# Attention scores of two graph layers: from a pair-sum matmul per unit to key terms spread once per layer

## The chip, the cores and the metric

The kernel runs on one core of a Trainium2 chip. The metric is the device time of one launch in microseconds (us). A core has five engines with queues of their own: TensorE (PE; its weight loads are listed as PEld), VectorE (DVE), ScalarE (ACT), GpSimd (POOL) and SyncE (SP), which here only issues DMAs. They run in order and wait for each other by semaphores that the kernel sets and waits on by hand.

## The reference, cut to what matters

Four graphs (batch elements) of 256 nodes each go through two graph-attention layers and then a transformer block (attention with 16 query and 4 key heads, then a mixture of 8 experts). Only the graph layers are touched by the change:

```python
feat = jnp.einsum('nf,hfo->hno', x, W)
attn_self = jnp.einsum('hno,ho->hn', feat, a_self)
attn_neigh = jnp.einsum('hno,ho->hn', feat, a_neigh)
e = attn_self[:, :, None] + attn_neigh[:, None, :]
e = jax.nn.leaky_relu(e, LRELU_ALPHA)              # 0.2
e = e + MASK_VAL * (1.0 - adj)[None, :, :]         # -1e10
alpha = jax.nn.softmax(e, axis=-1)
out = jnp.einsum('hnm,hmo->hno', alpha, feat) + b[:, None, :]
...
return jax.nn.elu(out)
```

There are H = 8 heads with 32 outputs each; `adj` is the layer-normed input `x` (256 x 256). The query node n has the "self" term, the key node m the "neigh" term. A softmax over m doesn't change when a term that depends on n alone is added to its row.

## The kernel before

Nodes are split in T = 2 tiles of 128 (queries on the partitions). A **unit** is one query tile with two heads: 128 x 2 x 256 scores, so 512 columns. A layer has NU = 8 units, k = 0 to 7, with `t, hp = divmod(k, 4)`: units 0 to 3 are the four head pairs of tile 0, units 4 to 7 those of tile 1.

The order of all work is written out by hand in STEPS = 48 steps. In each step every engine first does `gat(b, a)`, the graph work of that step, and then the work of the transformer block. The program is: the 48 graph steps of batch element 0 alone (the prologue); then a loop of three rounds, each with the 48 steps of the graph layers of element b + 1 woven into the block of element b; then the block of the last element alone. Where the graph work lies is set by step tables:

```python
TERMS_AT = (1, 22)
PARTS_AT = (2, 24)
PAIRS_AT = (3, 26)
UNIT_AT = ((5, 6, 7, 8, 9, 10, 11, 12), (28, 29, 30, 31, 32, 33, 34, 35))
SCORE_LAG, TRANS_LAG, PV_LAG = 1, 4, 5
```

So the first layer's units share their steps with the projection `qkv` and the turning of queries and keys (QKV_AT steps 1 to 11, n = 0 to 11; `turn` from step 6), and the second layer's with the output projection (`oproj`, eight parts in steps 24 to 31), the second norm and the experts.

What a layer does before, line by line. L400 (PE) makes the self and neigh terms. DVE splits both into three bf16 parts (L877 to L881), PE transposes the parts (L408), DVE copies them out (`partsT`, 48 rows, L884) and makes `pair_l` (L886), whose rows hold the self parts and ones. In step PAIRS_AT, ACT makes `pair_r` for heads 0 to 3 (L618) and POOL for heads 4 to 7 (L727): neigh parts and ones. L414 computes the features into the PSUM bank `zb`, and ACT copies them out (L613).

Per unit, before: at its step PE makes one bf16 matmul, 48 x 512, of `pair_l` and `pair_r` (L424), which leaves self + neigh of all pairs in `zb`; ACT copies it negated to SBUF (`zs`, L625); DVE takes the leaky relu of the negative (`lr`, L895, one instruction of 512 columns). A step later DVE adds the mask and takes the row's minimum in two instructions of 256 (L904, into `tt`, a ring of 3), and POOL turns that into score minus maximum (L735, two instructions). Four steps after the first, PE transposes `tt` (L432, bank `tb`), ACT takes the exponential (`gpT`, L630), and a step later PE multiplies by the features (L443, bank `ob`). `zb` is one bank: its users (L414 and each L424) wait by `z_free` until ACT has copied it.

Of the block, the lines that the prediction speaks of: L509 (`qkv` matmuls), L647 and L648 (ACT: raw copy and square), L963 and L966 (DVE: rope product and sum of squares), L775 (POOL: rope product), L715 to L761 (POOL: Newton steps of the norm), L979 and L984 (DVE: keys), L994 (DVE: row maximum of the block's scores), L666 (ACT: their exponential), L565 (`oproj` and `down` matmuls), L1014 to L1021, L1077, L1078, L1080 (DVE: residual and second norm), L1025 (DVE: copy of the transposed normed rows), L463 (PE: experts). Setup on DVE: L1137, L1138 (`apply_terms`) and `rope_tables`.

## Time and profile before

| | |
|---|---|
| runs | 677.07, 676.18 and 681.5 us, median 677.07 us |
| the profiled execution | span 676.1 us from the first to the last instruction |
| around the span | the lowest run is 676.18 us, so 0.1 us, the median 1.0 us |
| busy | PE 89%, PEld 66%, DVE 65%, POOL 43%, ACT 39% of the span |
| granted TensorE clock | 0.944 over the span |
| prologue | about 0 to 97 us |
| rounds | about 151 us each, from 97 us on |

The busy shares are means over stretches with different limits, so the views by stretch (below) say more: in a round, the first 45 us or so are shared by DVE, POOL and PE, and the middle is PE's.

### The profile page before, as it was taken

How to read it: one execution, taken by the hardware profiler on the slowest of the kernel's cores; microseconds unless marked ns; L12 is line 12 of the kernel's file. 1: busy time of each engine (PE TensorE's matmuls, PEld its weight loads, DVE VectorE, ACT ScalarE, POOL GpSimd, SP SyncE). 2: the span in 40 equal slices, each digit the busy share in tenths (PEclk: the TensorE clock that was granted, in tenths of full speed). 3: DMA queues.
4: the chain of work that ended last, by engine and by line, in shares of the span. 5: the costliest groups of instructions: out<-in, count | busy, mean ns of one | idle time of the engine just before them, and what ended most of it. 6: DMA issues, size and time to landing. Idle time of an engine off the chain costs nothing.

```text
span 676.1 us, 11574 instructions
## 1 busy us (share of the span) xinstructions
PE 604.8 (89%) x3140; PEld 445.9 (66%) x3140; DVE 441.0 (65%) x1277; ACT 266.7 (39%) x653; POOL 292.0 (43%) x588
## 2 busy tenths in 40 slices
PE   2786938979999998879999998879999998999998
PEld 1573933559678873558778973458777974676786
DVE  5727537975738756985738765986738766565363
ACT  2313305546533304636633304647633303674020
POOL 1514325885424023886425023886424126773000
PEclk9997558898999998979999998989999999999999
DMA  8900000000000000000000000000000000000000
GB/s 313 380 6 0 2 16 4 1 2 1 0 1 2 2 26 10 4 0 2 0 1 1 1 26 10 1 0 1 1 1 1 1 1 16 1 1 1 1 1 16
DMA packets 8305, 14.51 MB, mean 21 GB/s; under 512 B 860, under 2 KB 7068, under 8 KB 7988
## 3 DMA queue, kind: packets, MB, share of 16 engines
q1 hardware_dynamic: 8244, 13.76, 5.8%
q8 instruction: 31, 0.51, 0.3%
q14 instruction: 30, 0.25, 0.1%
HBM read 12.70 MB, written 1.05 MB: 20 GB/s over the span
## 4 chain that ended last, share of the span: by engine, by line
PE 56%; DVE 16%; issue 13%; POOL 9%; ACT 4%; POOLq 1%; DMA 1%; DVEq 0%; ACTq 0%; SPq 0%
PE bank L565 10%; PE bank L463 9%; PE ob L443 9%; PE bank L523 5%; PE tb L432 5%; PE bank L542 4%; DVE tt L904 3%; POOL m L775 2%; PE bank L538 2%; PE bank L534 2%; PE bank L509 2%; DVE lr L895 2%; PE zb L424 1%; ACT prob L666 1%; PE zb L414 1%
## 5 line engine op out<-in xcount | busy, mean ns | idle before, releaser
L735 POOL TENSOR_SCALAR tt<-tt,gmn 128x256 f32<-128x256 f32 x128 | 77.1, 613 | 64.1 <-DVE gmn L904 63.5
L509 PE MATMUL bank<-wqkv_sb,hT 128*128 128x512 f32 x192 | 97.9, 648 | 0.0
L666 ACT ACTIVATE prob<-bank,sneg,rms 128x128 f32<-128x128 f32 (+1 forms) x128 | 64.0, 507 | 68.5 <-DVE sneg L995 67.7
L775 POOL TENSOR_TENSOR m<-early,rope_s 128x256 f32<-128x256 f32 x80 | 70.8, 908 | 42.1 <-ACT early L647 41.8
L463 PE MATMUL bank<-m,wgu_sb 128*128 128x128 f32 (+1 forms) x480 | 86.6, 330 | 1.0 <-DVE m L1025 0.6
L791 POOL TENSOR_SCALAR prob<-prob,srcp 128x128 f32<-128x128 f32 (+1 forms) x128 | 53.7, 436 | 55.5 <-DVE srcp L1066 55.4
L463 PEld LDWEIGHTS bank<-m,wgu_sb 128*128 128x128 f32 x480 | 71.2, 191 | 9.2 <-issue 2.2
L443 PEld LDWEIGHTS ob<-feat,gpT 128*128 128x128 f32 x512 | 75.8, 227 | 0.8 <-issue 0.6
L443 PE MATMUL ob<-feat,gpT 128*128 128x33 f32 x512 | 75.2, 297 | 0.0
L895 DVE SCALAR_TENSOR_TENSOR lr<-zs 128x512 f32<-128x512 f32 x64 | 50.9, 797 | 25.3 <-ACT zs L625 22.6
L904 DVE CUSTOM_DVE_ANT_0 tt<-lr,maskv 128x256 f32<-128x256 f32 x128 | 62.3, 522 | 3.5 <-issue 2.9
L523 PE MATMUL bank<-kT,qT 128*128 128x128 f32 (+1 forms) x256 | 62.3, 360 | 0.9 <-ACT prob L666 0.9
L625 ACT ACTIVATE zs<-zb 128x512 f32<-128x512 f32 x64 | 38.3, 599 | 59.7 <-PE zb L424 56.5
L509 PEld LDWEIGHTS bank<-wqkv_sb,hT 128*128 128x128 f32 x192 | 36.3, 203 | 38.0 <-issue 35.0
L565 PE MATMUL bank<-wo_sb,qT 128*128 128x256 f32 x256 | 59.7, 383 | 0.3 <-ACT qT L672 0.3
L647 ACT ACTIVATE early<-bank 128x512 f32<-128x512 f32 x40 | 24.1, 603 | 89.8 <-PE bank L509 89.8
L565 PEld LDWEIGHTS bank<-wo_sb,qT 128*128 128x128 f32 x256 | 47.3, 190 | 10.0 <-issue 4.5
L432 PE MATMUL tb<-cst,tt 128*128 128x128 f32 x256 | 48.8, 322 | 4.6 <-ACT gpT L630 3.8
L523 PEld LDWEIGHTS bank<-kT,qT 128*128 128x128 f32 x256 | 41.4, 199 | 12.4 <-issue 6.3
L994 DVE TENSOR_REDUCE smx<-bank 128x2 f32<-128x512 f32 (+1 forms) x48 | 33.0, 686 | 24.8 <-PE bank L525 21.8
L630 ACT ACTIVATE gpT<-tb 128x512 f32<-128x512 f32 x64 | 38.4, 599 | 20.4 <-PE tb L432 19.9
L432 PEld LDWEIGHTS tb<-cst,tt 128*128 128x128 f32 x256 | 34.5, 169 | 17.1 <-issue 7.6
(151 smaller groups left out, 1026.5 us busy)
## 6 DMA issues: line engine op xcount, KB each, us to landing
wqkv_sb<-wqkv_dram SPq DMA_DIRECT2D x1, 3072.0 KB, 12.4
wgu_sb<-wgu_dram SPq DMA_DIRECT2D x2, 1408.0 KB, 11.2
wo_sb<-wo_dram SPq DMA_DIRECT2D x1, 2048.0 KB, 17.8
wd_sb<-wd_dram SPq DMA_DIRECT2D x1, 1408.0 KB, 15.6
xin<-x_dram SPq DMA_DIRECT2D x4, 256.0 KB, 2.7
out_dram<-rows SPq DMA_DIRECT2D x8, 128.0 KB, 1.9
rows<-gat_rows_dram SPq DMA_DIRECT2D x1, 512.0 KB
cst<-consts_dram SPq DMA_DIRECT2D x1, 425.0 KB, 3.6
```

Of the source, the lines that this page charges most:

```text
L432: mm = pe.transpose(tb[:, (h * T + m) * P:(h * T + m + 1) * P], tt[:, k % 3, h, m * P:(m + 1) * P], ident)
L443: mm = pe.matmul(ob[:, hh * FE:(hh + 1) * FE], gpT[:, k % 3, h, m, :], feat[:, m, hh, :], start=(m == 0), stop=(m == T - 1))
L463: mm = pe.matmul(ps[:, m * N + c0:m * N + c1], wgu_sb[:, m, k, n * P:(n + 1) * P], tokT[:, k, c0:c1], start=(k == 0), stop=(k == KT - 1))
L509: mm = pe.matmul(ps[:, :], hT[:, k, t * P:(t + 1) * P], wqkv_sb[:, k, c * G * HD:(c + 1) * G * HD], start=(k == 0), stop=(k == KT - 1))
L523: pe.matmul(ps[:, i * nk:(i + 1) * nk], qT[:, G * g + h, t * P:(t + 1) * P], kT[:, g, 0:nk], start=True, stop=False)
L565: mm = pe.matmul(bank_of(w)[:, 0:D], lhs[:, k, t * P:(t + 1) * P], rhs[:, k, :], start=(k == 0), stop=(k == end - 1))
L666: ins = act.activation(prob[:, n % 5, i * nk:(i + 1) * nk], ps[:, i * nk:(i + 1) * nk], ACT.Exp, bias=sneg[:, n, i:i + 1], scale=rq(g, t, ...
L735: ins = pool.tensor_scalar(tt[:, k % 3, h, :], tt[:, k % 3, h, :], -1.0, gmn[:, k % 3, h:h + 1], ALU.mult, ALU.add)
L775: ins = pool.tensor_tensor(dst[:, :, c, :], src[:, :, 1 - c, :], s_, ALU.mult)
L791: ins = pool.tensor_scalar(part_, part_, srcp[:, n, i:i + 1], 1.0, ALU.mult, ALU.mult)
L895: dve.scalar_tensor_tensor(lr[:, k % 2, :], zs[:, k % 2, :], 0.2, zs[:, k % 2, :], ALU.mult, ALU.min)\
L904: ins = dve.tensor_tensor_reduce(tt[:, k % 3, h, :], lr[:, k % 2, h * N:(h + 1) * N], maskv[:, t, :], 1.0, 3e38, ALU.add, ALU.min, gmn[:, ...
```

## The change

The key terms are spread over all 128 partitions once per layer, and the query term becomes a per-partition scalar. With s the self and n the neigh term, leaky(s + n) - 0.2 s = max(n + 0.8 s, 0.2 n), and the softmax is the same.

- DVE keeps `own` = 0.8 s (one small instruction more, 128 x 16) and splits only the neigh terms into three bf16 parts; `parts` and `partsT` have 128 columns and rows (zeros beyond 24), `pair_l` and `pair_r` go.
- In step PAIRS_AT, for each of the NG = 4 head pairs: PE waits for `zb`, and two bf16 matmuls of 256 columns with the constant `pick` column (broadcast to 128 x 128 as the weights) leave the neigh terms of two heads on all partitions; ACT copies the bank to `nb1` (128 x 512); POOL writes `nb2` = 0.2 `nb1` (128 x 512). PE's four turns stand one behind another in its queue, each behind ACT's copy of the one before.
- Per unit, PE's matmul and ACT's copy go. DVE does two instructions of 256 columns, max(`nb1` + own, `nb2`), in place of one of 512. They write straight into `tt`, now a ring of 4; the mask step works on it in place. Units 0 to 3 wait for `nb2`, units 4 to 7 for the transposes of the unit four before.
- Setup: the constants come in three DMAs instead of one (the first is shorter; the rope angles and the causal mask come later, into buffers that are used only afterwards, which adds two DMAs ahead of the block's weights in SP's queue, and `in_gat` is waited for at 112 instead of 80); a small copy on POOL makes `pick`, a memset on DVE clears `parts`.

```diff
@@ DVE, terms and parts @@
-                        link_a(b, dve.tensor_copy(parts[:, :, 0, :], ps))
-                        dve.tensor_tensor(sn_res[:, :, :], ps, parts[:, :, 0, :], ALU.subtract).then_inc(t_free, 1)
+                        neigh = ps[:, :, H:2 * H]
+                        hi, mid, lo = (parts[:, :, p * H:(p + 1) * H] for p in range(NP))
+                        link_a(b, dve.tensor_copy(hi, neigh))
+                        dve.tensor_tensor(neigh_res[:, :, :], neigh, hi, ALU.subtract)
+                        dve.tensor_scalar(own[:, :, :], ps[:, :, 0:H], 0.8, None, ALU.mult).then_inc(t_free, 1)
...
-                        dve.tensor_copy(partsT[:, :], tb[0:KZ, 0:N // 2].bitcast(BF16)).then_inc(t_free, 1)
-                        dve.wait_ge(t_free, t_value(b, l, 1) + 1)
-                        dve.tensor_scalar(pair_l[:, :], partsT[:, :], cst[0:KZ, C_SELF:C_SELF + 1], cst[0:KZ, C_NEIGH:C_NEIGH + 1],
-                                          ALU.mult, ALU.add).then_inc(pair_l_ready, 1)
+                        dve.tensor_copy(partsT[:, :], tb[:, 0:N // 2].bitcast(BF16)).then_inc(t_free, 1)
@@ PE @@
-                    for k in units(l, a):
...
-                        pe.wait_ge(z_free, z_value(b, l, k + 1))
-                        pe.matmul(zb[:, :], pair_l[:, t * P:(t + 1) * P],
-                                  pair_r[:, 2 * hp:2 * hp + 2, :].rearrange("k h m -> k (h m)"), start=True, stop=True)\
-                          .then_inc(z_full, 1)
+                    if a == PAIRS_AT[l]:
+                        pe.wait_ge(t_free, t_value(b, l, 1) + 1)
+                        for hp in range(NG):
+                            pe.wait_ge(z_free, z_value(b, l, hp + 1))
+                            if hp == 0:
+                                pe.nop(nofuse=True)
+                            for h in range(2):
+                                mm = pe.matmul(zb[:, h * N:(h + 1) * N], pick[:, 2 * hp + h:2 * hp + h + 1].broadcast_to([P, P]), partsT[:, :], start=True, stop=True)
+                            mm.then_inc(z_full, 1)
@@ ACT @@
-                        act.wait_ge(pair_l_ready, b * 2 + l + 1)
-                        for h in range(H // 2):
-                            ins = act.activation(pair_r[:, h, :], partsT[:, :], ACT.Identity, bias=cst[0:KZ, C_ONE + h:C_ONE + h + 1],
-                                                 scale=cst[0:KZ, C_PICK + h:C_PICK + h + 1])
...
-                    for k in units(l, a):
-                        act.wait_ge(z_full, z_value(b, l, k + 1))
-                        act.wait_ge(lrelu_done, unit(b, l, k) + 1)
-                        act.activation(zs[:, k % 2, :], zb[:, :], ACT.Copy, scale=-1.0).then_inc(z_free, 1)
+                        for hp in range(NG):
+                            act.wait_ge(z_full, z_value(b, l, hp + 1))
+                            act.activation(nb1[:, hp, :], zb[:, :], ACT.Copy).then_inc(z_free, 1)
@@ POOL @@
-                        pool.wait_ge(pair_l_ready, b * 2 + l + 1)
-                        pool.nop(nofuse=True)
-                        for h in range(H // 2, H):
-                            ins = pool.tensor_scalar(pair_r[:, h, :], partsT[:, :], cst[0:KZ, C_PICK + h:C_PICK + h + 1],
-                                                     cst[0:KZ, C_ONE + h:C_ONE + h + 1], ALU.mult, ALU.add)
...
+                        for hp in range(NG):
+                            pool.wait_ge(z_free, z_value(b, l, hp + 1) + 1)
+                            pool.nop(nofuse=True)
+                            pool.tensor_scalar(nb2[:, hp, :], nb1[:, hp, :], 0.2, 1.0, ALU.mult, ALU.mult).then_inc(nb2_ready, 1)
@@ DVE, units @@
                     for k in units(l, a):
-                        dve.wait_ge(z_free, z_value(b, l, k + 1) + 1)
-                        if k >= 2:
-                            dve.wait_ge(score_ready, unit(b, l, k) - 1)
-                        dve.scalar_tensor_tensor(lr[:, k % 2, :], zs[:, k % 2, :], 0.2, zs[:, k % 2, :], ALU.mult, ALU.min)\
-                           .then_inc(lrelu_done, 1)
+                        t, hp = divmod(k, NG)
+                        if t == 0:
+                            dve.wait_ge(nb2_ready, (b * 2 + l) * NG + hp + 1)
+                        if k >= 4:
+                            dve.wait_ge(t_full, t_value(b, l, k - 2))
+                        for h in range(2):
+                            cut = slice(h * N, (h + 1) * N)
+                            ins = dve.scalar_tensor_tensor(tt[:, k % 4, h, :], nb1[:, hp, cut], own[:, t, 2 * hp + h:2 * hp + h + 1],
+                                                           nb2[:, hp, cut], ALU.add, ALU.max)
+                        ins.then_inc(lrelu_done, 1)
                     for k in units(l, a - SCORE_LAG):
                         t, hp = divmod(k, H // 2)
-                        dve.wait_ge(lrelu_done, unit(b, l, k) + 3)
-                        if k >= 3:
-                            dve.wait_ge(t_full, t_value(b, l, k - 1))
+                        dve.wait_ge(lrelu_done, unit(b, l, k) + 1)
                         dve.nop(nofuse=True)
                         for h in range(2):
-                            ins = dve.tensor_tensor_reduce(tt[:, k % 3, h, :], lr[:, k % 2, h * N:(h + 1) * N], maskv[:, t, :], 1.0, 3e38,
-                                                           ALU.add, ALU.min, gmn[:, k % 3, h:h + 1])
+                            ins = dve.tensor_tensor_reduce(tt[:, k % 4, h, :], tt[:, k % 4, h, :], maskv[:, t, :], -1.0, 3e38,
+                                                           ALU.add, ALU.min, gmn[:, k % 4, h:h + 1])
@@ setup @@
-            sp.dma_start(cst[:, :], consts).then_inc(in_cst, 16)
+            sp.dma_start(cst[:, :], consts[:, 0:C_KEPT]).then_inc(in_cst, 16)
...
+            sp.dma_start(angles, consts[:, C_COS:C_CAUSAL]).then_inc(in_gat, 16)
+            sp.dma_start(causal_in, consts[:, C_CAUSAL:C_END]).then_inc(in_gat, 16)
...
+            pool.tensor_copy(pick[:, :], cst[:, C_PICK:C_PICK + H]).then_inc(pick_ready, 1)
...
+            link(dve.memset(parts[:, :, :], 0.0))
```

## Rows read from the trace of the kernel before

**Rows 1.** By stretch: length, busy (x) of PE, PEld, DVE, ACT, POOL, clock.

```profile
100.00:150.00 50.00, 44.73 (x184) 24.81 (x183) 40.55 (x93) 25.28 (x55) 36.78 (x67) 0.92 0.01 2
150.00:200.00 50.00, 48.62 (x282) 38.09 (x283) 27.39 (x80) 27.00 (x80) 20.96 (x49) 0.97 0.00 1
200.00:250.00 50.00, 49.77 (x310) 41.63 (x309) 38.82 (x137) 13.58 (x30) 15.03 (x31) 1.00 0.03 7
```

**Rows 2.** Groups by line and shape: count, busy us, mean ns, idle before.

```profile
L735 POOL TENSOR_SCALAR tt<-tt,gmn 128x256 f32<-128x256 f32 x128 | 77.1, 613 | 64.1 <-DVE gmn L904 63.5
...
L895 DVE SCALAR_TENSOR_TENSOR lr<-zs 128x512 f32<-128x512 f32 x64 | 50.9, 797 | 25.3 <-ACT zs L625 22.6 <-DVE h_y L1078 0.6 <-DVE maskv L872 0.2
...
L625 ACT ACTIVATE zs<-zb 128x512 f32<-128x512 f32 x64 | 38.3, 599 | 59.7 <-PE zb L424 56.5 <-DVE lr L895 3.2
...
L727 POOL TENSOR_SCALAR pair_r<-partsT,cst 48x256 bf16<-48x256 bf16 x32 | 23.3, 735 | 35.3 <-DVE pair_l L886 34.2 <-POOL rms L719 1.1
...
L1042 DVE SCALAR_TENSOR_TENSOR early<-pT,bank 128x256 f32<-128x256 f32 x44 | 18.4, 419 | 0.7
```

**Rows 3.** The prologue's second layer in order of time: start, length.

```profile
60.44 0.54 PE L424 MATMUL zb<-pair_r,pair_l 48*128 48x512 bf16 x1 [1.14 <-ACT zs L625]
...
61.76 0.58 PE L424 MATMUL zb<-pair_r,pair_l 48*128 48x512 bf16 x1 [0.78 <-ACT zs L625]
```

**Rows 4.** A round's first part in order of time, steps 2 to 6.

```profile
107.74 0.28 DVE L884 COPY partsT<-tb 48x256 bf16<-48x256 bf16 x1
...
108.27 0.59 ACT L648 ACTIVATE early<-bank 128x512 f32<-128x512 f32 x1
...
111.35 1.98 PE L509 MATMUL bank<-wqkv_sb,hT 128*128 128x512 f32 x4
...
115.75 3.92 POOL L727 TENSOR_SCALAR pair_r<-partsT,cst 48x256 bf16<-48x256 bf16 x4 [0.36 <-POOL rms L719]
...
118.28 3.55 PE L509 MATMUL bank<-wqkv_sb,hT 128*128 128x512 f32 x4
...
118.37 0.88 DVE L963 TENSOR_TENSOR m<-early,rope_c 128x512 f32<-128x512 f32 x1
...
119.77 1.15 DVE L895 SCALAR_TENSOR_TENSOR lr<-zs 128x512 f32<-128x512 f32 x1
...
120.84 0.94 DVE L904 CUSTOM_DVE_ANT_0 tt<-lr,maskv 128x256 f32<-128x256 f32 x1
...
121.72 0.42 DVE L904 CUSTOM_DVE_ANT_0 tt<-lr,maskv 128x256 f32<-128x256 f32 x1
```

**Rows 5.** The same round, steps 11 and 12 in order of time.

```profile
141.39 1.10 DVE L895 SCALAR_TENSOR_TENSOR lr<-zs 128x512 f32<-128x512 f32 x1 [2.42 <-ACT zs L625]
...
150.87 0.69 DVE L895 SCALAR_TENSOR_TENSOR lr<-zs 128x512 f32<-128x512 f32 x1 [1.76 <-ACT zs L625]
...
151.38 0.66 PE L432 MATMUL tb<-cst,tt 128*128 128x128 f32 x4 [2.66 <-ACT gpT L630]
```

**Rows 6.** The columns of rows 1, around a gap of PE.

```profile
116.00:118.00 2.00, 0.63 (x5) 0.46 (x5) 2.00 (x3) 0.82 (x2) 2.00 (x3) 1.00 0.00 0
118.00:120.00 2.00, 2.00 (x5) 0.77 (x5) 2.00 (x4) 1.09 (x2) 2.00 (x3) 0.64 0.00 0
120.00:122.00 2.00, 2.00 (x5) 0.86 (x4) 2.00 (x4) 0.00 (x0) 1.50 (x2) 0.51 0.01 4
```

**Rows 7.** A round's second layer in order of time.

```profile
199.26 0.39 PE L424 MATMUL zb<-pair_r,pair_l 48*128 48x512 bf16 x1
...
199.57 1.99 PE L565 MATMUL bank<-wo_sb,qT 128*128 128x256 f32 x8
199.76 0.60 ACT L625 ACTIVATE zs<-zb 128x512 f32<-128x512 f32 x1 [1.65 <-PE zb L424]
200.39 0.69 DVE L895 SCALAR_TENSOR_TENSOR lr<-zs 128x512 f32<-128x512 f32 x1 [0.39 <-ACT zs L625]
...
207.32 1.13 PE L463 MATMUL bank<-m,wgu_sb 128*128 128x128 f32 x8 [0.18 <-DVE m L1025]
```

86 lines of the change are left out of this document (36 added, 50 removed).

## The prediction

> **What bounds the kernel now.** I read the busy time by stretch first, then the groups by line, then the order of time of one round (97 to 248 us) and of the prologue.
>
> The stretches [rows 1] show three regimes in a round. In the first 45 us or so (steps 1 to 12, first layer's units) nobody is alone: PE is busy 44.7 of 50 us, DVE 40.6, POOL 36.8. After it PE is busy 48.6 and 49.8 of 50 us; the last row has DVE at 38.8 as well. So a microsecond of PE counts in the middle of the round, and in its first part it counts only beyond some slack.
>
> In the first part [rows 4] DVE runs without a pause from its first leaky relu at 117.2 us on. There its instructions with two SBUF inputs have two lengths: the mask step takes 0.42 us when POOL is quiet and 0.94 us while POOL works (120.84 against 121.72 us); the relu takes 0.69 us [rows 7] against 1.15 us [rows 4]. The price is about half a microsecond per instruction, whether of 256 or of 512 columns. The Trainium skill (SBUF — State Buffer, "SBUF: two separate sides") explains it: VectorE with two SBUF inputs and GpSimd share a port pair as an exclusive lock, held for a whole instruction. By that rule two instructions of 256 pay the wait twice; the trace's two lengths agree, and it is a rival below.
>
> At the end of the first part [rows 5] the old order itself costs something: at 141.4 us DVE has idled 2.42 us, and at 150.9 us 1.76 us, for ACT's copy of a unit's pair sum, and PE at 151.4 us idled 2.66 us for ACT's exponential, which stood behind that copy. Over the run DVE idles 22.6 us for this copy [rows 2], much of it in the prologue, where PE is the bound anyway.
>
> **PE, what goes.** 64 pair-sum matmuls. In a round's second layer one takes 0.31 us of PE's time (199.26 to 199.57 us, rows 7), so 8 are 2.5 us. How much comes back depends on who is next. The first four stand ahead of PE's 207.32 us matmul, which already waited 0.18 us for DVE's copy of the transposed rows [rows 7]; DVE's own work from the residual to that copy doesn't shorten except for small waits such as the 0.39 us at 200.39 us, about 0.8 us in sum, against 4 x 0.15 = 0.6 us that the relu grows (below). I take 0.2 us of these 1.2 us. Of the last four (1.2 us) I take 0.9, since DVE is nearly full there too. In the prologue PE is the bound from the first transposes on, one matmul takes 0.54 us [rows 3] and two per layer lie in the chain: 4 x 0.54 = 2.2 us.
>
> **PE, what comes.** The four turns of PAIRS_AT. Each turn's matmuls wait for ACT's copy of the turn before, through one bank, and everything of PE's queue stands behind them. The nearest rows are the same ping-pong in the prologue [rows 3]: 1.32 us from one pair matmul to the next (60.44 to 61.76 us) at the lower clock. At the full clock a matmul of 512 columns is some 0.2 us shorter (0.54 - 0.31), so 1.1 us a turn: three turns and the last pair's 0.25 us, 3.55 us in which PE does about 1 us of work. Two weight loads instead of one in a turn are within this (bounds 3.0 to 4.5 us). Nothing hides it in the second layer, since step 26 lies amid `oproj`, PE's own stretch. So there: 3.55 - 0.2 - 0.9 = +2.45 us a round.
>
> **The clock.** PE ran 0.63 us in the 2 us from 116 us, and then the granted clock went to 0.64 and 0.51, which is the lower level, 1.2 GHz instead of 2.4 [rows 6]; the `qkv` group of 118.28 us took 3.55 us where that of 111.35 us took 1.98 [rows 4], so one such fall costs about 1.6 us. The new turns are a longer stretch with as little work. I take a fall in every second one: +0.8 us a round in the second layer (0 to 1.6), which makes +3.25. The Trainium skill (TensorE: Matmul & The Clock Gate, "What's actually happening") has the throttled state as the default and activity as what releases it; the rows agree, and by it alone one would count the fall in all turns, some 2 us more over three rounds.
>
> **The turns in the first layer of a round.** PE would begin at 108.0 us, when DVE has copied `partsT` (107.74 + 0.28), but ACT is busy to 108.86 [rows 4], so the copies run 108.9, 110.0, 111.1, 112.2, and PE is free at about 112.1 instead of 107.5 us. `qkv` groups 2 and 3 then end at 115.7, group 4 at 117.5 us and, with ACT's 0.6 us, its raw copy is there at 118.2 us. DVE wants it at 118.37 [rows 4]. So it costs nothing at the full clock and 1.6 us when the clock falls; I take 0.5. The groups after it have some 3 us of slack, and PE no longer does the units' 0.31 us each.
>
> **DVE.** The relu was 64 x 0.69 us undisturbed; now it is 128 of 256 columns. The trace has no such instruction on two SBUF inputs with a pointer scalar; L1042, same operation and size with one PSUM input, takes 0.42 us [rows 2], the mask step of 256 the same. So 0.84 against 0.69: +0.15 us a unit, up to 2 x 0.94 - 1.15 = +0.73 while POOL works. In the first part five units precede the Newton steps that the scores wait for: between 0.75 and 3.6 us, of which I take 1.5, since POOL works during the first units only; the other three units, 0.5. Against that stand `pair_l` (0.34 us; the new `own` costs 0.2), taken as -0.3 on the way to step 3, the 2.42 us wait of 141.39 us, which goes because units 4 to 7 now wait for PE's transposes of the same step, done long before, and about 0.5 us by which ACT comes sooner to the exponential that PE waits for at 151.38 us [rows 5]. What is late next there is ACT's exponentials of the block, which stay. First part: +0.5 + 1.5 + 0.5 - 0.3 - 2.4 - 0.5 = -0.7 us a round (bounds -3 to +4).
>
> **ACT and POOL.** ACT loses eight copies and four `pair_r` per layer and gains four copies; ACT is the bound nowhere, so beyond the waits above this is nothing. POOL loses four `pair_r` of 0.735 us mean [rows 2], 3.92 us in a round's first part [rows 4], and gains four instructions of 512 columns. The nearest, L735, is 0.61 us for 256 [rows 2] with disturbance, so at most 1.2 each when doubled, and not below 0.61: 2.5 to 4.9 us against 2.9 to 3.9. I take no difference: they start at the same place, behind the Newton steps at 115.4 us, since ACT's copies are done by then.
>
> **Prologue.** The matmuls give 2.2 us. The first relu pair, followed by the second before the first mask step, is 2 x 0.15 later plus POOL's delay: 0.5 us in the first layer. In the second the chain features, turn, copy, `nb2`, relu takes the place of `pair_r`, matmul, copy, relu; I find the first relu at the same time, but POOL's first shift stands behind its fourth `nb2`, 0.7 us later; `own` is 0.2. So -2.2 + 0.5 + 0.7 + 0.2 = -0.8 us. Setup: two DMAs more are issued before `in_gat` is complete and the waits on it, with DVE needing it only after 12 us; the memset and the `pick` copy are 0.1 us. I cost these at nothing; if the first weights' terms came late, it would be a microsecond once.
>
> **Sum.** Three rounds of (3.25 - 0.7) and -0.8: +6.9 us; with the half microsecond by which I let PE's turns be longer than the two-turn row says (two weight loads each, 6 times about 0.1), +7.5. The profiled execution has 676.1 us, which gives 683.6; the median lies 1.0 us above its span, so 684.6 us.
>
> **Rivals.**
> *The decoupling wins.* DVE's waits for ACT in the first part (2.42 and 1.76 us) both become time, PE's clock doesn't fall, and the first part's end comes 4 us earlier: per round 2.45 - 4.2 - 0.3 + 0.75, so -1.3; with the prologue -0.8, about -5 us, 672 us. It decides against the stall once the first part gives back more than 2.45 us a round. For it: the rows 5 waits. Against: the second has PE's own chain behind it, and POOL's Newton steps lie under both. Beyond -1%, the turns' stall would also have to be covered, which needs work of PE that doesn't exist in step 26, or the first part to gain 6 us.
> *A wash.* The stall counts in the second layer (+2.45), no fall of the clock, the first part gains 2: +0.5 a round, 677 to 680 us.
> *The port decides.* Each relu half waits for a POOL instruction in the first part: 8 x 0.73 = 5.8 us a round instead of 2.0, and the clock falls at all turns (+0.8 + 1.1): 3 x 5.7 = 17 us more than the forecast, of which DVE catches up about half in its waits, so 694 us. It decides where POOL is busy more than half of DVE's relu time; L735 and L775 are spread so in the first part alone.
>
> **How the numbers follow.** A measurement of this kernel tells about 1% from nothing, 670.3 to 683.8 us. The forecast's case (681 to 690; at its upper end turns of 4.5 us) has 0.47, of it 0.15 below 683.8; the port and clock case 0.14; the wash 0.25; the decoupling 0.14, of it 0.04 at the 672 worked out and 0.10 beyond, if the waits that go shorten POOL's and ACT's chains too. So slower 0.32 + 0.14 = 0.46, same 0.15 + 0.25 + 0.04 = 0.44, faster 0.10. The range 671 to 694 leaves out the largest gains and half of the port case.
>
> **What would show it.** In the changed profile: PE's matmuls into `zb` at about 1.1 us a turn with a wait for ACT's copy, both in steps 3 and 26, and the clock below 1 behind some; relu halves at 0.42 us in the second layer and up to 0.94 in the first part; no idle time of DVE for ACT at the end of the first part; `nb2` at 0.7 to 1.2 us. Wrong it would be if PE idled for something else at step 26, so that the turns cost nothing, or if the first part's length moved by more than 3 us.

## The result, and the profile after

The changed kernel takes 684.6 us against 680.05 us before (medians of 14 runs each, taken in turn on the same chip): a ratio of 1.0084, 95% interval 1.0059 to 1.0108. A second measurement of the same file gave 685.2 against 678.6 us, 1.0107 (1.0071 to 1.0143). So it is slower by nearly 1%, just beyond the 670.3 to 683.8 us that the prediction took for no change.

The profile read here is of that second measurement, because the execution profiled in the first was a disturbed one. Its span is 682.2 us against 676.1 before. The page's first part and the two rows of its slices that matter:

```profile
span 682.2 us, 11417 instructions
## 1 busy us (share of the span) xinstructions
PE 591.9 (87%) x3140; PEld 449.8 (66%) x3140; DVE 449.1 (66%) x1342; ACT 235.9 (35%) x589; POOL 292.0 (43%) x589
...
PE   3585938979988996979988996979988998999998
...
PEclk9997557979999997989999997989989999999999
```

PE's share fell from 89 to 87%, ACT's from 39 to 35%. Work was removed, and the time grew.

The groups of the new instructions (number of instructions, busy us, mean ns, idle time ahead of them). They answer to [rows 2]:

```profile
L721 POOL TENSOR_SCALAR tt<-tt,gmn 128x256 f32<-128x256 f32 x128 | 77.6, 616 | 50.1 <-DVE gmn L895 49.6
...
L887 DVE SCALAR_TENSOR_TENSOR tt<-nb,own 128x256 f32<-128x256 f32 x128 | 72.8, 611 | 2.6 <-POOL nb L716 1.3 <-DVE h_y L1069 0.5 <-DVE maskv L860 0.2
```

DVE's 22.6 us of waits for ACT's copy ahead of the leaky relu are down to 2.6 us, of any cause. POOL has the same 0.61 us instruction as before, with 14 us less idle time ahead of it. The price is on DVE: 72.8 us for the relu instead of 50.9. In the second layer, where little disturbs it, a half takes 0.48 us in the median, so a unit takes 0.96 us where it took 0.69.

The second layer of a round, PE alone, in order of time (start, length, idle time before):

```profile
189.75 1.24 PE L560 MATMUL bank<-wo_sb,qT 128*128 128x256 f32 x5
190.83 0.38 PE L420 MATMUL zb<-partsT,pick 128*128 128x256 bf16 x2
191.90 0.39 PE L420 MATMUL zb<-partsT,pick 128*128 128x256 bf16 x2 [0.69 <-ACT nb L614]
192.98 0.39 PE L420 MATMUL zb<-partsT,pick 128*128 128x256 bf16 x2 [0.69 <-ACT nb L614]
194.06 0.39 PE L420 MATMUL zb<-partsT,pick 128*128 128x256 bf16 x2 [0.69 <-ACT nb L614]
194.29 5.99 PE L560 MATMUL bank<-wo_sb,qT 128*128 128x256 f32 x27
...
204.13 0.44 PE L541 MATMUL bank<-cst,m 128*128 128x128 f32 x2 [1.04 <-DVE m L1071]
...
208.11 1.13 PE L458 MATMUL bank<-m,wgu_sb 128*128 128x128 f32 x8 [1.39 <-DVE m L1016]
```

From the first turn to the next `oproj` matmul PE needs 194.29 - 190.83 = 3.46 us for four turns of 0.39 us, at 1.08 us a turn. The last row answers to the last of [rows 7]: PE now waits 1.39 us for DVE's copy of the transposed rows, where it waited 0.18 us, and 1.04 us for another result of DVE at 204.13 us, where it waited for nothing.

The turns in the first layer of the same round, and the clock after them (length, busy of PE, PEld, DVE, ACT, POOL, granted clock):

```profile
107.39 0.38 PE L420 MATMUL zb<-partsT,pick 128*128 128x256 bf16 x2
109.36 0.39 PE L420 MATMUL zb<-partsT,pick 128*128 128x256 bf16 x2 [1.58 <-ACT nb L614]
110.44 0.39 PE L420 MATMUL zb<-partsT,pick 128*128 128x256 bf16 x2 [0.69 <-ACT nb L614]
111.52 0.61 PE L420 MATMUL zb<-partsT,pick 128*128 128x256 bf16 x2 [0.69 <-ACT nb L614]
111.92 6.45 PE L504 MATMUL bank<-wqkv_sb,hT 128*128 128x512 f32 x12
```

```profile
108.00:110.00 2.00, 0.39 (x2) 0.12 (x2) 1.60 (x3) 1.52 (x4) 1.59 (x2) 1.00 0.00 0
110.00:112.00 2.00, 0.87 (x5) 0.53 (x6) 1.72 (x10) 0.98 (x2) 1.15 (x5) 0.70 0.00 0
112.00:114.00 2.00, 2.00 (x4) 0.94 (x4) 1.54 (x7) 0.60 (x1) 1.43 (x7) 0.50 0.01 4
```

The second turn waits 1.58 us for ACT's first copy, PE is free at 111.92 us, and from the last turn on the clock is at its lower level, 1.2 GHz.

Steps 11 and 12, which answer to [rows 5]:

```profile
139.11 1.90 DVE L887 SCALAR_TENSOR_TENSOR tt<-nb,own 128x256 f32<-128x256 f32 x2
...
142.70 0.44 PE L512 MATMUL bank<-cst,m 128*128 128x128 f32 x1 [3.55 <-ACT early L637]
```

```profile
138.00:142.00 4.00, 1.15 (x9) 0.80 (x7) 3.86 (x9) 2.77 (x11) 3.90 (x7) 0.94 0.01 2
142.00:146.00 4.00, 3.30 (x13) 2.87 (x14) 3.35 (x7) 2.62 (x6) 4.00 (x6) 0.50 0.00 0
```

DVE begins its relu at once, without a wait for a copy, and PE's wait of 2.66 us for the exponential at step 12 is gone: PE has no wait between 143 and 152 us. But PE idles 3.55 us at the head of the block's `turn` of step 11, for ACT's copies (`early`), and runs at half clock behind that gap. The gap is not new. The kernel before has it in its first and second round as follows, and with 3.92 us in the third:

```profile
142.97 0.30 PE L517 MATMUL bank<-cst,m 128*128 128x128 f32 x1 [2.19 <-ACT early L648]
...
297.94 0.45 PE L517 MATMUL bank<-cst,m 128*128 128x128 f32 x1 [3.94 <-ACT early L648]
```

The changed kernel has 3.55 us in each round, so more than before in the first round and less in the two others.

To see where the time lies I took the starts of PE's first `qkv` matmul, last `qkv` matmul, first `oproj` matmul and so on, in both profiled executions. One execution stands for each kernel, and such stretches vary by a microsecond or two with where the clock happens to fall. In us:

| stretch | before | after | difference | forecast |
|---|---|---|---|---|
| start to the first `qkv` (prologue) | 100.2 | 97.9 | -2.3 | -0.8 |
| first `qkv` to first `oproj`, per round | 88.1, 88.6, 88.8 | 87.8, 86.7, 88.1 | -0.3, -1.9, -0.8 | -0.7 |
| first `oproj` to the next `qkv`, per round | 64.8, 64.6, 63.8 | 67.9, 69.8, 68.7 | +3.1, +5.1, +4.9 | +3.25 |
| last element's block | 117.1 | 115.4 | -1.7 | 0 |
| sum | | | +6.1 | +6.9, and +7.5 with the 6 x 0.1 for weight loads |

### The profile page after: what moved, and what is told of

Read it like the earlier page. It is cut to its first block, busy times and chain, and to the rows that moved or that the text cites. A ratio compares the mean times of both kernels' runs of the same rounds, so it can differ in the third digit from the quotient of the medians.

```text
span 691.6 us, 11417 instructions
## 1 busy us (share of the span) xinstructions
PE 601.5 (87%) x3140; PEld 456.7 (66%) x3140; DVE 448.6 (65%) x1342; ACT 236.2 (34%) x589; POOL 292.5 (42%) x589
## 4 chain that ended last, share of the span: by engine, by line
PE 62%; DVE 20%; issue 8%; ACT 5%; POOL 3%; DMA 1%; DVEq 1%; ACTq 0%; POOLq 0%; SPq 0%
PE bank L560 11%; PE ob L438 8%; PE bank L458 7%; PE bank L518 6%; PE bank L504 6%; DVE tt L887 4%; PE bank L537 4%; PE tb L427 4%; DVE tt L895 3%; PE zb L410 2%; PE bank L533 2%; PE bank L529 2%; ACT nb L614 2%; DVE m L954 1%; PE zb L420 1%
## 5 line engine op out<-in xcount | busy, mean ns | idle before, releaser
L504 PE MATMUL bank<-wqkv_sb,hT 128*128 128x512 f32 x192 | 101.5, 672 | 0.0
L458 PEld LDWEIGHTS bank<-m,wgu_sb 128*128 128x128 f32 x480 | 71.8, 193 | 12.8 <-issue 5.8
L438 PEld LDWEIGHTS ob<-feat,gpT 128*128 128x128 f32 x512 | 78.2, 233 | 0.8 <-issue 0.6
L438 PE MATMUL ob<-feat,gpT 128*128 128x33 f32 x512 | 77.3, 302 | 0.0
L887 DVE SCALAR_TENSOR_TENSOR tt<-nb,own 128x256 f32<-128x256 f32 x128 | 72.7, 610 | 2.5 <-POOL nb L716 1.2
L504 PEld LDWEIGHTS bank<-wqkv_sb,hT 128*128 128x128 f32 x192 | 38.7, 215 | 39.8 <-issue 38.9
L518 PE MATMUL bank<-kT,qT 128*128 128x128 f32 (+1 forms) x256 | 63.9, 366 | 0.9 <-ACT prob L655 0.9
L560 PEld LDWEIGHTS bank<-wo_sb,qT 128*128 128x128 f32 x256 | 50.1, 199 | 9.3 <-issue 2.5
L895 DVE CUSTOM_DVE_ANT_0 tt<-tt,maskv 128x256 f32<-128x256 f32 x128 | 56.0, 473 | 0.0
L716 POOL TENSOR_SCALAR nb<-nb 128x512 f32<-128x512 f32 x32 | 23.2, 733 | 67.8 <-ACT nb L614 66.7
L427 PEld LDWEIGHTS tb<-cst,tt 128*128 128x128 f32 x256 | 37.0, 175 | 16.1 <-POOL tt L721 12.5
## 6 DMA issues: line engine op xcount, KB each, us to landing
wo_sb<-wo_dram SPq DMA_DIRECT2D x1, 2048.0 KB, 17.4
```

The costliest lines, as they stand in the source:

```text
L427: mm = pe.transpose(tb[:, (h * T + m) * P:(h * T + m + 1) * P], tt[:, k % 4, h, m * P:(m + 1) * P], ident)
L438: mm = pe.matmul(ob[:, hh * FE:(hh + 1) * FE], gpT[:, k % 3, h, m, :], feat[:, m, hh, :], start=(m == 0), stop=(m == T - 1))
L458: mm = pe.matmul(ps[:, m * N + c0:m * N + c1], wgu_sb[:, m, k, n * P:(n + 1) * P], tokT[:, k, c0:c1], start=(k == 0), stop=(k == KT - 1))
L504: mm = pe.matmul(ps[:, :], hT[:, k, t * P:(t + 1) * P], wqkv_sb[:, k, c * G * HD:(c + 1) * G * HD], start=(k == 0), stop=(k == KT - 1))
L518: pe.matmul(ps[:, i * nk:(i + 1) * nk], qT[:, G * g + h, t * P:(t + 1) * P], kT[:, g, 0:nk], start=True, stop=False)
L560: mm = pe.matmul(bank_of(w)[:, 0:D], lhs[:, k, t * P:(t + 1) * P], rhs[:, k, :], start=(k == 0), stop=(k == end - 1))
```

## The experiments

Twelve runs of kernels. Each was compared with the kernel before, run in turn with it on the same chip; "ratio" is to that kernel, with its 95% interval. The kernel before drifted by a few tenths of a per cent between series, so a difference between two experiments is given by the medians and, where that says something else, by the ratios (one per cent is 6.8 us).

**1. The changed kernel again.** 

> The changed kernel once more, as the neighbour for the others on this chip. Its ratio to the kernel before was 1.0084. Every theory expects 1.006 to 1.011 again, some 4 to 7 us more than before.

Measured: 685.2 us, ratio 1.0107 (1.0071 to 1.0143). The others are measured against this.

**2. The turns spread over four steps.** In place of four turns in step PAIRS_AT, one in each of four steps, on PE, ACT and POOL:

```diff
+TURN_STEPS = ((0, 1, 2, 3), (0, 1, 2, 3))
+def turns(l, a):
+    return [hp for hp in range(NG) if PAIRS_AT[l] + TURN_STEPS[l][hp] == a]
...
-                    if a == PAIRS_AT[l]:
-                        for hp in range(NG):
+                    for hp in turns(l, a):
```

> The four turns of a layer (PE's two matmuls into zb, ACT's copy, POOL's nb2) stand in four steps, 3 to 6 and 26 to 29, instead of one, so that PE finds the copy of the turn before done. Nothing else changes. Theory S (the turns' stall of PE is the cost, 3 x 1.08 us in each of six layers woven into a round, about 3.2 us in a second layer and up to 2 in a first): 3 x (3.2 + 1.5) = 14 us less than the changed kernel at most, of which the clock that doesn't fall may add some more; I expect 9 to 15 less, 670 to 676 us on a chip where the kernel before has 680. Rival P (the split relu and its wait for POOL's port set the time): within 3 us of the changed kernel. Rival C (what the old coupling gave back is zero and PE merely waits elsewhere): 3 to 6 less.

Measured: 676.3 us, ratio 0.9936 (0.9902 to 0.997). That is 9 us below the changed kernel by the medians, 11.6 by the ratios. In the second layer each turn now lies behind eight `oproj` matmuls, and none waits:

```profile
189.29 0.38 PE L427 MATMUL zb<-partsT,pick 128*128 128x256 bf16 x2
189.50 1.89 PE L567 MATMUL bank<-wo_sb,qT 128*128 128x256 f32 x8
191.24 0.38 PE L427 MATMUL zb<-partsT,pick 128*128 128x256 bf16 x2
191.45 1.89 PE L567 MATMUL bank<-wo_sb,qT 128*128 128x256 f32 x8
```

A turn costs PE 0.21 us (189.29 to 189.50), where it cost 1.08. The stretch from the first to the 17th `oproj` matmul went from 8.6 us to 5.4 in every round (5.2 before the change). Only the first turn still lies in it; up to the last `oproj` matmul, with all four, it is 17.9 us instead of 20.3 at the full clock (17.6 before), so 2.3 us a round, and the fall of the clock behind the turns is gone as well. The profiled execution took 680.4 us, 4 us above the median: in its third round the clock falls in the experts, of which more at the end.

**3. One turn instead of four.** PE makes only the first turn and signals for all four, so ACT and POOL go on as before. What is left out are the neigh terms of six of the eight heads.

```diff
                         for hp in range(NG):
+                            if hp:
+                                continue
...
-                            mm.then_inc(z_full, 1)
+                            mm.then_inc(z_full, NG)
```

> PE makes only the first of a layer's four turns; ACT still copies four times, from the same bank, and POOL works four times. The kernel so leaves out the neigh terms of six of the eight heads. It removes three turns of 1.08 us per layer from PE without moving anything. S: like the spread turns and up to 1.5 us less still, since 6 of 8 small matmuls per layer are gone (6 x 0.11 us x 6), so 10 to 17 us below the changed kernel. P: within 3 us of the changed kernel.

Measured: 670.1, 670.5, 680.8 and 686.1 us; the median of 675.6 is of too few and too scattered runs for an interval, and says little. The profiled execution (670.5 us) says more. It has 5.4 us for the first 16 `oproj` matmuls, as with the spread turns, and 17.0 us up to the last one, where the spread turns have 17.9. So of the 3.2 us that the three turns left out cost there when they stand together (20.3 less 17.0), spreading takes away 2.3, and about 0.9 us is what they cost PE even so.

**4. The relu in one instruction of 512 columns.** Left out is the query term of every second head.

```diff
-                        for h in range(2):
-                            cut = slice(h * N, (h + 1) * N)
-                            ins = dve.scalar_tensor_tensor(tt[:, k % 4, h, :], nb1[:, hp, cut], own[:, t, 2 * hp + h:2 * hp + h + 1],
-                                                           nb2[:, hp, cut], ALU.add, ALU.max)
+                        ins = dve.scalar_tensor_tensor(tt[:, k % 4, :, :].rearrange("p h n -> p (h n)"), nb1[:, hp, :],
+                                                       own[:, t, 2 * hp:2 * hp + 1], nb2[:, hp, :], ALU.add, ALU.max)
```

> The relu as one instruction of 512 columns with the query term of the unit's first head for both; the kernel so leaves out the query term of every second head. DVE's busy time in it falls from 128 x 0.57 to about 64 x 0.8, some 20 us over the run. S: DVE counts in a round's first part alone, 3 x 5 units x 0.3 to 0.7 us, so 3 to 8 us less than the changed kernel. P: 10 us or more less.

Measured: 685.8 us, ratio 1.0091 (1.0065 to 1.0118), the same as the changed kernel. The group of this instruction:

```profile
L885 DVE SCALAR_TENSOR_TENSOR tt<-nb,own 128x512 f32<-128x512 f32 x64 | 54.3, 854 | 5.5 <-PE tb L427 2.9 <-POOL nb L716 1.6 <-DVE h_y L1067 0.5
```

DVE gets back 18.5 us of busy time (72.8 to 54.3), and the run not one microsecond, where 3 to 8 us were expected. But that doesn't make the relu free. PE's two waits for DVE in the second layer, 1.04 and 1.39 us in the changed kernel, are shorter:

```profile
206.17 0.44 PE L541 MATMUL bank<-cst,m 128*128 128x128 f32 x2 [0.55 <-DVE m L1069]
...
209.67 1.13 PE L458 MATMUL bank<-m,wgu_sb 128*128 128x128 f32 x8 [0.90 <-DVE m L1014]
```

The experts' stretch is 33.2 us instead of 33.4, so at the full clock a round's second layer is 1.25 us shorter with the wide relu. In the profiled execution this is lost again to the clock, which falls behind the turns in two rounds of three (1.7 us each) where the changed kernel has one such fall and one in the experts, and to the first parts, which are 2.2 us longer in sum. That the totals agree is in part where the clock happened to fall.

**5. Both: spread turns and the wide relu** (with the same part left out as in 4). The edits are those of 2 and 4.

> The spread turns, and the relu as one instruction of 512 columns (the query term of every second head is left out). With the turns in one step the wide relu changed the time by nothing, though in its profile the way from the last output projection to the first expert matmul was 0.4 us shorter per round and the experts' 0.35. Theory M (the relu's width costs PE some 0.8 us a round, hidden there by where the clock fell): 2 to 4 us below the spread turns, about 673 where the kernel before has 679. Theory N (PE is the bound everywhere and DVE's relu is free): within 1 us of the spread turns, 676.

Measured: 669.9 us over five runs, ratio 0.9879 (0.9818 to 0.9939). Against the spread turns alone that is 6 us less by the medians and 4 by the ratios. The two intervals overlap, so the totals don't settle it. The profiled executions show the same 1.25 us a round in the second layer as in 4 (17.9 to 17.4 us, 2.2 to 1.7 and 33.4 to 33.2 for its three stretches), so the relu's width costs as much with the turns spread as with the turns together.

**6. The kernel before, with its relu in two halves.**

```diff
-                        dve.scalar_tensor_tensor(lr[:, k % 2, :], zs[:, k % 2, :], 0.2, zs[:, k % 2, :], ALU.mult, ALU.min)\
-                           .then_inc(lrelu_done, 1)
+                        for h in range(2):
+                            cut = slice(h * N, (h + 1) * N)
+                            ins = dve.scalar_tensor_tensor(lr[:, k % 2, cut], zs[:, k % 2, cut], 0.2, zs[:, k % 2, cut], ALU.mult, ALU.min)
+                        ins.then_inc(lrelu_done, 1)
```

> The kernel before with its leaky relu in two instructions of 256 columns, nothing else. It prices the split alone, in the old order of waits. M: +0.3 us per unit in 48 units, of which a third reaches the end, 3 to 6 us above the kernel before. N: 0 to 1.5 us above.

Measured: 680.9 us, ratio 0.9996 (0.9968 to 1.0024).

```profile
L897 DVE SCALAR_TENSOR_TENSOR lr<-zs 128x256 f32<-128x256 f32 x128 | 61.9, 524 | 22.9 <-ACT zs L625 20.5 <-DVE h_y L1080 0.6 <-DVE maskv L872 0.2
```

11 us more of DVE (50.9 in [rows 2]) cost nothing that can be measured there. Only 2 us of them come out of its wait for ACT, 22.6 us before and 20.5 now; the rest lies elsewhere off the path.

**7. The changed kernel with the units' PE work put back.** Two matmuls of 256 columns per unit, the same amount as the pair sum, into the same bank; nobody reads them.

```diff
+                    for k in units(l, a):
+                        pe.wait_ge(z_free, z_value(b, l, NG) + 1)
+                        for h in range(2):
+                            pe.matmul(zb[:, h * N:(h + 1) * N], pick[:, h:h + 1].broadcast_to([P, P]), partsT[:, :], start=True, stop=True)
```

> The changed kernel with a pair of 256-column matmuls given back to PE at the head of each unit's step, read by nobody. It prices what the removed 64 matmuls were worth. As I worked it out: 1.1 us of 2.5 per second layer, 2.2 in the prologue, 0 to 1 in a first layer, so 6 to 9 us above the changed kernel (685.2). Rival, from the first profiles (where the second layer's stretches got only 0.2 us shorter): 0.2 to 0.6 per woven layer and 2.2 in the prologue, 3 to 5 us above it.

Measured: 686.2 us, ratio 1.0098 (1.007 to 1.0126). The 64 matmuls that the change removes are worth nothing measurable in the total, where 3 to 9 us were expected. One reason is seen at steps 10 to 12 of the first round (windows, columns as above):

```profile
138.00:142.00 4.00, 1.91 (x11) 1.13 (x9) 3.77 (x9) 3.35 (x12) 4.00 (x7) 1.00 0.00 0
142.00:149.00 7.00, 6.39 (x51) 5.63 (x51) 6.86 (x16) 4.10 (x10) 6.71 (x11) 1.00 0.01 2
```

PE's gap at `turn` is 2.21 us instead of 3.55, since PE comes to it later; the copy that it waits for comes from ACT. The clock stays at 2.4 GHz through it, and the stretch from the last `qkv` to the first `oproj` takes 44.9 us in each round, where the changed kernel has 48.0, 47.0 and 46.9: 7.2 us gained. The other reason is the second layer. Its second round, less the 1.7 us of one fall, has the stretches of the changed kernel (20.3, 2.2 and 33.4 us up to the last `oproj`, to the experts and over them), so with PE's waits for DVE there the matmuls cost nothing; only the prologue is 1.8 us longer. The rest is the clock again: in this execution it falls behind the turns in all three rounds and in the experts in two, 8 us more than in the changed kernel's. So the agreement of the two totals is a balance of such falls, and not proof that the matmuls are free.

**8. ACT's copy and DVE's wait for it put back as well.** On top of 7, each unit's bank is copied by ACT, DVE's relu waits for that copy, and so does PE with the next unit's matmuls. (ACT's waits for the buffer `nb1` are left out of the cut.)

```diff
+                    for k in units(l, a):
+                        act.wait_ge(z_full, z_value(b, l, NG + 1 + k))
...
+                        act.activation(nb1[:, k % NG, :], zb[:, :], ACT.Copy).then_inc(z_free, 1)
@@ DVE, units @@
+                        dve.wait_ge(z_free, z_value(b, l, NG + 1 + k) + 1)
```

> The same, and ACT copies each unit's matmul over nb1 again, and DVE's relu waits for that copy: the old order of waits is back, with the new turns kept. Over unit_matmul it adds the coupling alone. If the waits of 2.4 and 1.8 us near the end of a round's first part cost what I took (2.9 us a round), it is 7 to 10 us above unit_matmul; if what is late next eats most of it, 2 to 4 us above.

Measured: 703.1 us (four runs), ratio 1.0365 (1.0305 to 1.0424), 17 us above 7, more than the 7 to 10 us expected. The chain is the one of [rows 5], there again:

```profile
144.58 0.60 ACT L626 ACTIVATE nb<-zb 128x512 f32<-128x512 f32 x1
145.30 1.61 DVE L900 SCALAR_TENSOR_TENSOR tt<-nb,own 128x256 f32<-128x256 f32 x2 [2.51 <-ACT nb L626]
146.78 0.30 PE L517 MATMUL bank<-cst,m 128*128 128x128 f32 x1 [2.70 <-ACT early L649]
```

In ACT's queue the copy stands behind the exponentials of the block, DVE stands behind the copy, and all that DVE owes the block stands behind the relu. Of the 17 us in its profiled execution, 3.3 lie in the prologue and some 4 in each round. The clock's falls are in this number: from the last `qkv` to the first `oproj` it is at 0.93 in each round, against 1.00 in 7. Taking this coupling away is the best part of the change. The number is for this kernel, which has the turns and `nb2` besides; how much of it the old kernel paid was not measured by itself.

**9. Spread turns in the second layer alone.**

```diff
-TURN_STEPS = ((0, 1, 2, 3), (0, 1, 2, 3))
+TURN_STEPS = ((0, 0, 0, 0), (0, 1, 2, 3))
```

> Only the second layer's turns are spread (steps 26 to 29); the first layer's stay together in step 3. It separates the two places of the stall. By my sum (second layer 3.2 us and half a fall of the clock a round, first layer at most 0.5): nearly all of the 9 us, so 675 to 678 where the changed kernel has 685. Rival: the first layer's stall is worth as much, through the clock and the start of the round: 680 to 681.

Measured: 675.5 us, ratio 0.995 (0.9923 to 0.9977), the same as with both layers spread (676.3, 0.9936). The stall in the first layer costs nothing that can be measured in the total; the 9 us are the second layer's.

**10. Spread turns, and PE kept busy ahead of the gap of step 11.** `warm(14)` is 14 bf16 matmuls of 256 columns into `zb`, which nobody reads, in the queue ahead of the block's `turn` 6.

```diff
+            def warm(count):
+                pe.nop(nofuse=True)
+                for _ in range(count):
+                    pe.matmul(zb[:, 0:N], pick[:, 0:1].broadcast_to([P, P]), partsT[:, :], start=True, stop=True)
...
+                if kind == "turn" and n == 6 and not isinstance(b, int):
+                    pe.wait_ge(z_free, z_value(b + 1, 0, NG) + 1)
+                    warm(14)
```

> The spread turns, and in step 11 of a round, ahead of the turn for which PE has waited 3.9 us, 14 matmuls of 256 columns that nobody reads (about 1.5 us of work inside the gap). Theory G (the removed matmuls' time turns into a longer gap of PE there, over which the clock falls, and the following stretch then costs 2 to 3 us more: 47 to 48 us against 44.9 with the units' matmuls given back): with the clock held the stretch from the last qkv to the first output projection comes to about 45 us, so 5 to 9 us below the spread turns' 676. Rival (DVE and ACT set that stretch, the clock doesn't count): within 1 us of the spread turns, and slower if the filler delays PE.

Measured: 668.9 us, ratio 0.9844 (0.9806 to 0.9883), 7.4 us less than with spread turns alone (6.3 by the ratios, and 6.7 less than run 9, which was measured in the same series), for work that computes nothing. How much of it is the gap of step 11 isn't settled. In the profiled executions the stretch from the last `qkv` to the first `oproj` is 50.0, 47.3 and 47.3 us with the spread turns, 47.0, 47.0 and 46.9 in run 9, and 46.6, 46.6 and 47.3 here; in the third round the clock falls once in spite of the filler. That is 4.1 us against the one and 0.4 against the other. The rest lies in the rounds' first parts and, against run 2, in the fall in the experts.

**11. The same with a second filler**, `warm(12)` ahead of the transposes of the parts in step 2.

```diff
                     if a == PARTS_AT[l]:
+                        if l == 0 and not isinstance(b, int):
+                            pe.wait_ge(z_free, z_value(b, l, 0))
+                            warm(12)
```

> As fill_turn, and 12 such matmuls also in step 2, ahead of the parts' transposes, where PE waits 2.5 us in rounds two and three and the clock falls after. G: another 1 to 3 us below fill_turn, if the qkv groups that follow get the full clock and what waits behind them is the bound. Rival: the groups there have slack to DVE, so nothing, or up to 1 us slower in round one, where the gap is only 1.5 us.

Measured: 665.4 us (664.3 to 666.7 over six runs), ratio 0.9801 (0.9763 to 0.9839): 20 us below the changed kernel and 13 below the one before. It is 3.5 us below 10; the two intervals overlap, but the six runs of each, of one series, don't (664.3 to 666.7 against 667.2 to 669.9). In its three rounds the clock doesn't fall once. The gap of the first round with spread turns and no filler, then with the fillers:

```profile
136.00:142.00 6.00, 2.57 (x10) 2.25 (x11) 5.69 (x13) 5.34 (x15) 6.00 (x8) 0.72 0.00 0
142.00:149.00 7.00, 7.00 (x30) 6.10 (x29) 3.21 (x9) 2.29 (x7) 5.87 (x17) 0.51 0.01 2
```

```profile
137.00:142.00 5.00, 2.66 (x24) 2.28 (x22) 4.76 (x11) 4.57 (x14) 5.00 (x7) 1.00 0.00 0
142.00:149.00 7.00, 6.31 (x52) 5.53 (x51) 6.83 (x19) 3.40 (x10) 6.34 (x14) 1.00 0.01 2
```

```profile
136.87 1.69 PE L467 MATMUL zb<-partsT,pick 128*128 128x256 bf16 x14
...
140.90 0.30 PE L531 MATMUL bank<-cst,m 128*128 128x128 f32 x1 [2.34 <-ACT early L655]
```

1.69 us of filler leaves 2.34 us of a gap of 3.9, the clock stays at 2.4 GHz, and in the 7 us from 142 us on PE runs 52 recorded matmuls instead of 30.

**12. The kernel before with the same fillers**, to see what the change is worth at a clock that holds. They use `pair_l` and `partsT`, and write into the block's own bank at step 11; the other one, in step 2, is as in 11 and not shown.

```diff
+                if kind == "turn" and n == 6 and not isinstance(b, int):
+                    pe.wait_ge(free[bk], b * FILLS[bk] + turn + 1)
+                    warm(14, ps)
```

> The kernel before with the same two fillers: 14 matmuls of 256 columns ahead of the turn of step 11 (into the turn's own bank, since zb is in use there) and 12 ahead of the parts' transposes of step 2. It holds the clock in the kernel before as fill_both does, so that the change can be weighed without the clock. Theory G: the clock cost the kernel before nearly as much as the spread one, 7 to 11 us, so 668 to 672 where it has 679, and the change with spread turns is worth 3 to 6 us (fill_both has 665.4). Rival (the clock's cost is the doing of the change): within 2 us of the kernel before.

Measured: 683.9 us, ratio 1.0066 (1.0034 to 1.0098); slower than without.

```profile
143.84 2.68 PE L465 MATMUL bank<-partsT,pair_l 48*128 48x256 bf16 x14 [3.94 <-ACT early L660]
```

The experiment missed its aim. The bank that I gave the filler comes free only with the copy that PE waits for anyway, so the 14 matmuls ran after the gap of 3.94 us, largely at the lower clock, and only added 2.68 us. `zb` would have been another wait of its own there, since the units use it. It says nothing on what the old kernel would take at a held clock.

## Why the prediction came out right

The kind and the place of the cost were right: PE's stall at the second layer's turns, with a fall of the clock behind some. That the median came to 684.6 us to the tenth is luck, since several terms were off and cancelled in part. By the prediction's own steps:

**The turns of the second layer** (forecast 3.55 us each; "Nothing hides it in the second layer"). Measured 8.64 against 5.17 us up to the 17th `oproj` matmul, +3.5 us in all three rounds, with 1.08 us a turn where 1.1 was taken. The matmul pairs add nothing for their second weight load, so what the sum added for it wasn't there (called half a microsecond, it went in as 6 x 0.1). Runs 2 and 9 confirm place and kind: spread, the stall is gone, and the time falls by 9 to 11.6 us over three rounds, 3.0 to 3.9 a round.

**What the eight removed matmuls give back there.** This is the mis-sized term. Of the first four I took 0.2 us; they gave 0, because PE's waits for DVE there grew from 0.18 to 2.43 us in sum: PE arrives earlier and DVE doesn't. Of the last four I took 0.9 us; the experts' stretch fell from 33.7 to 33.4 us at the full clock, 0.3. So 0.3 us came back instead of 1.1. Most of what is missing went to DVE's halves: I had 0.15 us more a unit and they take 0.27 more, which is 8 x 0.12 = 1.0 us that I hadn't counted, and run 4 shows that their width does reach PE, with 1.25 us a round. Run 7 agrees that the matmuls' time becomes PE's waits here: put back, they leave the layer's stretches as they are.

**The clock.** I took a fall in every second one of the second layer's turns, +0.8 us a round. Of the six rounds in the profiled executions of the changed kernel and of the wide relu, three show it: from the 17th to the last `oproj` matmul they take 13.3 us instead of 11.6, and 12.8 instead of 11.1, so 1.7 us each (1.6 was taken), 0.9 a round. Here is one, in the third round of the profile after, PE's granted clock behind the turns:

```profile
503.00:506.00 3.00, 1.44 (x9) 0.46 (x7) 0.00 (x0) 1.34 (x3) 1.09 (x2) 1.00 0.00 0
506.00:509.00 3.00, 2.49 (x8) 2.02 (x9) 0.00 (x0) 1.05 (x2) 1.39 (x3) 0.62 0.00 0
```

A fall behind every turn, the harsher count, isn't what these rows show. The second round of the profile after has a fall that I had not priced, in the experts at 373.6 us: their stretch takes 35.0 us instead of 33.4. So in this execution there is +3.5 for the turns, -0.3 for the matmuls and (1.7 + 1.6) / 3 = +1.1 for the clock, together +4.3; the stretches gave +3.1, +5.1 and +4.9, mean 4.4, against 3.45 forecast with the weight loads.

**The turns of the first layer** (forecast 0.5 us, PE free at about 112.1 us). PE was free at 111.92 us, the clock did fall behind them in the first round, and most of it was taken by slack: run 9 with these turns together is as fast as run 2 with them apart, and its stretches from the first `qkv` to the first `oproj` are 1.4 us longer in the sum of three rounds. So 0 to 0.5.

**DVE's halves.** Undisturbed they take 0.48 us (0.42 taken), with a mean of 0.61 over the run. The relus grew by 21.9 us over the eight layers, 2.7 us in each, where I had 2.0 for a first layer and 1.2 (8 x 0.15) for a second, so the size was too low. In the first part the term cost nothing that is seen: the wide relu of run 4 doesn't shorten it, and run 6 adds 11 us of DVE to the kernel before and loses nothing measurable. In the second layer it costs 1.25 us a round (runs 4 and 5). The rival in which the port decides (694 us) is refuted for this kernel, since it needed the first part. The measured halves take 0.47 to 1.04 us and the whole ones 0.73 to 1.31, so at most about the same 0.57 us is added, whatever the length. The Trainium skill (SBUF — State Buffer, "SBUF: two separate sides") has the shared pair of ports as a lock that is held for a whole instruction; the two ranges agree with it. Most of the 18.5 us between runs 1 and 4 is no such wait, though: 64 x (2 x 0.48 - 0.75) = 13 us of it are there in undisturbed instructions too.

**The decoupling.** I counted the waits of [rows 5] (2.42 us on DVE, 0.5 of PE's 2.66) and had -0.7 us for the first part of a round. It measured -0.3, -1.9 and -0.8, near the forecast on average, but the parts are others. By run 8 against run 7 the coupling costs some 4 us a round in this kernel. The stretch from the last `qkv` to the first `oproj` is 49.0 to 49.2 us before, 48.0, 47.0 and 46.9 in the changed kernel, and 44.9 in run 7, so 1 to 2 us arrive where 4 could. The granted clock over this stretch is 0.93 to 0.97 before, 0.93 to 0.96 in the changed kernel and 1.00 in run 7: the 2 to 3 us between the last two go with the gap of step 11 (3.55 against 2.21 us) and the half clock behind it. I had priced the clock behind the turns alone; this place was outside my steps. It exists before the change too, with gaps of 2.2 to 3.9 us, so the change didn't make it. Runs 10 and 11 took 7 and 3.5 us off with work in that gap and in its like in step 2, of which the profiles put only a part on the gap of step 11. The rival "the decoupling wins" had the gain right in kind but not in size; without the second layer's stall the change does come out ahead, run 2 at 676 us against 679.

**The prologue** (-0.8 forecast, -2.3 measured). The 2.2 us of matmuls came back (run 7, with matmuls again, has a prologue 1.8 us longer), and the additions for a later relu and POOL's fourth `nb2` don't show: `nb2` takes 0.65 us in the median, near the low end of 0.61 to 1.2, and the turns run at 1.30 us in its first layer and 1.08 in its second. **The last block** (-1.7 us, nothing forecast): the kernel before has a fall of the clock between 572 and 576 us (0.57) and the one after has none in its last block; one execution each, so I make nothing of it.

What stays open: whether the change would beat the old order with the clock held in both. Run 12 was meant for it and missed. And the 17 us of run 8 are the coupling's price in the changed kernel, not a measurement of what the old one paid. Where the clock falls differs from one execution to the next, and each kernel has only one profiled execution here, so the shares of the clock are of these executions.

## What to carry to other kernels

A ping-pong between two engines through one bank shouldn't stand in one piece in the queue of the engine that bounds the kernel: the same four turns cost 1.08 us each together and 0.21 us each with other work between them. Waits of one engine for another at the head of a step, with all else queued behind them, can be worth much more than the instructions that they belong to (17 us here, with the falls of the clock that came with them, against about nothing for 64 matmuls). When two totals agree, look at the stretches before calling a piece of work free: the wide relu gains 1.25 us a round that its total hides. Before counting saved work of the bounding engine as time, ask who sets its next start: if it is another engine's chain, the saving becomes a longer gap, and on TensorE a longer gap can cost the clock behind it; a filler must then have a buffer that is free before the gap, not at its end.

## What the runs showed of the hardware

14 small bf16 matmuls, 1.69 us, in a gap of 3.9 us of run 11's first round: the granted clock was 1.00 over the 7 us behind it, where without them it had been 0.51, and it stayed at 1.00 in the other rounds too. In run 10 it held in two rounds of three, and the run was 7.4 us shorter (676.3 to 668.9). In the kernel before, the same number of small matmuls after such a gap took 2.68 us and didn't help. The Trainium skill (TensorE: Matmul & The Clock Gate, "What's actually happening") has activity as what releases the throttle; these runs agree, run 10's third round apart. Here it is the place of the activity, not its use, that counted.

A fall of the clock couldn't be read from the program here. In run 2 the experts of the second and third round do the same work, and PE's waits in and ahead of it are the same (1.38, 0.24 and 0.46 us). These are the same 14 us of the two rounds, from 10.3 us after the experts' first matmul on:

```profile
368.00:382.00 14.00, 14.00 (x106) 13.41 (x106) 11.29 (x46) 5.37 (x13) 2.53 (x4) 1.00 0.01 2
520.88:534.88 14.00, 14.00 (x70) 14.00 (x69) 7.76 (x31) 4.00 (x10) 2.31 (x4) 0.51 0.01 2
```

PE is busy without a pause in both, at 2.4 GHz in one and at 1.2 in the other, and the experts' stretch takes 33.4 and 39.9 us. The profiled executions of the changed kernel and its variants have falls there in some rounds, the three of the kernel before and its variants in none of nine; whether the longer waits for DVE bring them on is not shown.

The leaky relu on two SBUF inputs with a per-partition scalar takes 0.48 us for 256 columns when undisturbed, a little more than the 0.42 us of the same operation with one PSUM input [rows 2], and 0.75 us for 512 columns, so two halves are 0.21 us longer than one whole.
